# Mixture of experts: the down projection as three f32r products with features on the partitions

## What was changed

- down(e) now has the output features on the partitions and the 512 tokens moving. Its operands are split in high and low f32r parts, and it takes three products for each of the 4 blocks of hidden features: 12 products of 512 columns in place of 16 f32 products of 128. The bias is one f32 product for a chunk in place of four.
- ScalarE writes gelu to one f32 tile `h32` (a single buffer) and makes the high part of blocks 0 to 2. VectorE makes the high part of block 3 and all four low parts. W2 is split once, ahead of the loop.
- The gates now vary along the free axis. So they are written to DRAM and read back spread over all 128 partitions (`gall`, 128 x 8 x 512 f32, 2 MB for a chunk), in two buffers. VectorE multiplies and adds in two instructions of 512 elements in place of four of 128.
- The sum is turned back by four transposes of TensorE (`turn_back`), and the end of a chunk (`finish`, `finish_norm`, the store) moves into the next turn. x_turn moves from behind down(0) to behind down(2), and the router product from behind down(3) to behind down(4); VectorE's norm moves from behind e = 0 to behind e = 1, and logits from e = 3 to e = 4.
- h32 and the spread gates lie on the bytes of w1 and w2, which are dead once they are split.

```diff
-        w1, b1, w2 = sb("w1", [P, NX, FE]), sb("b1", [P, NX, NF]), sb("w2", [P, NX, NF, D])
+        b1 = sb("b1", [P, NX, NF])
+        shared = sb("shared", [P, NF * CH + 2 * NE * CH])
+        w1 = shared[:, 0:NX * FE].rearrange("q (e f) -> q e f", e=NX)
+        w2 = shared[:, NX * FE:2 * NX * FE].rearrange("q (e n f) -> q e n f", e=NX, n=NF)
+        h32 = shared[:, 0:NF * CH].rearrange("q (n f) -> q n f", n=NF)
+        gall = [shared[:, (NF + p * NE) * CH:(NF + (p + 1) * NE) * CH].rearrange("q (e f) -> q e f", e=NE) for p in range(2)]
         w1h, w1l = sb("w1_high", [P, NX, FE], F32R), sb("w1_low", [P, NX, FE], F32R)
+        w2h, w2l = sb("w2_high", [P, NX, NF, D], F32R), sb("w2_low", [P, NX, NF, D], F32R)
         xh, xl = two("x_high", [P, CH], F32R), two("x_low", [P, CH], F32R)
         b2, wr = sb("b2", [NX, D]), sb("router_w", [P, NE])
-        x, xT, hT, acc, o = two("x", [P, TC, D]), two("xT", [P, CH]), two("hT", [P, NF, CH]), two("acc", [P, TC, D]), two("out", [P, TC, D])
+        x, xT, o = two("x", [P, TC, D]), two("xT", [P, CH]), two("out", [P, TC, D])
+        hh, hl = two("h_high", [P, NF, CH], F32R), two("h_low", [P, NF, CH], F32R)
...
+        accT, weighed, z = two("accT", [P, CH]), two("weighed", [P, CH]), sb("z", [P, TC, D])
...
+            def spread(c, p):
+                sp.wait_ge(gT_done, c + 1)
+                if isinstance(c, int) and c == 0:
+                    sp.wait_ge(w2l_done, 1)
+                sp.dma_start(scratch_g[p], gT[p][1:NX, :]).then_inc(g_stored[p], 16)
+                sp.wait_ge(g_stored[p], (c - p) * 8 + 16)
+                sp.dma_start(gall[p], scratch_g[p].partition_broadcast(P)).then_inc(g_ready[p], 16)
...
             def body(c, p, front, back):
-                if back:
-                    sp.wait_ge(o_done, c)
-                    sp.dma_start(out[bass.ds((c - 1) * CH, CH), :].rearrange("(t q) f -> q t f", q=P),
-                                 o[1 - p][:]).then_inc(stored[1 - p], 16)
+                if ends(c):
+                    store(c - 2, p)
+                if front:
+                    spread(c, p)
...
                 if e == 0:
                     pe.wait_ge(gT_done, c + 1)
-                wait_if(pe, acc_done, c * NX + e - 1)
-                pe.wait_ge(gelu_done, (c * NX + e) * NF + NF)
+                    if isinstance(c, int) and c == 0:
+                        pe.wait_ge(w2l_done, 1)
+                wait_if(pe, read_done, c * NX + e - 1)
+                if e == 0:
+                    nc.tensor.matmul(flat(ps_o[r]), b2[:], gT[p][:], start=True, stop=False)
+                for f in range(NF):
+                    pe.wait_ge(low_done, (c * NX + e) * NF + f + 1)
+                    nc.tensor.matmul(flat(ps_o[r]), w2h[:, e, f, :], hh[r][:, f, :], start=(e > 0 and f == 0), stop=False)
+                    nc.tensor.matmul(flat(ps_o[r]), w2h[:, e, f, :], hl[r][:, f, :], start=False, stop=False)
+                    last = nc.tensor.matmul(flat(ps_o[r]), w2l[:, e, f, :], hh[r][:, f, :], start=False, stop=(f == NF - 1))
+                last.then_inc(down_done, 1)
+            def turn_back(c, p, routers):
+                pe.wait_ge(acc_done, (c + 1) * NE)
+                pe.wait_ge(logit_done, routers)
                 for t in range(TC):
-                    tok = slice(t * P, (t + 1) * P)
-                    if e == 0:
-                        nc.tensor.matmul(ps_o[r][:, t, :], gT[p][:, tok], b2[:], start=True, stop=False)
-                    for f in range(NF):
-                        last = nc.tensor.matmul(ps_o[r][:, t, :], hT[r][:, f, tok], w2[:, e, f, :],
-                                                start=(e > 0 and f == 0), stop=(f == NF - 1))
-                last.then_inc(down_done, 1)
+                    last = nc.tensor.transpose(ps_r[:, t, :], accT[p][:, t * P:(t + 1) * P], k["ident"][:])
+                last.then_inc(back_done, 1)
...
+                wait_if(pe, z_done, c - 1)
...
+                        if e == 0 and ends(c):
+                            turn_back(c - 2, p, c)
+                        if front and e == 3:
                             x_turn(c, p)
-                        if front and e == 4:
+                        if front and e == 5:
...
+            def high(c, p, e, f):
+                r = (p + e) % 2
+                act.wait_ge(gelu_done, (c * NX + e) * NF + f + 1)
+                nc.scalar.activation(hh[r][:, f, :], h32[:, f, :], ACT.Copy).then_inc(high_done, 1)
             def gelu(c, p, e):
-                r = (p + e) % 2
-                wait_if(act, down_done, c * NX + e - 1)
                 for f in range(NF):
                     act.wait_ge(up_done, (c * NX + e) * NF + f + 1)
-                    nc.scalar.activation(hT[r][:, f, :], flat(ps_h[f]), ACT.Gelu_apprx_tanh, bias=b1[:, e, f:f + 1]).then_inc(gelu_done, 1)
+                    wait_if(act, low_done, (c * NX + e - 1) * NF + f + 1)
+                    nc.scalar.activation(h32[:, f, :], flat(ps_h[f]), ACT.Gelu_apprx_tanh, bias=b1[:, e, f:f + 1]).then_inc(gelu_done, 1)
+                    if f == 0:
+                        wait_if(act, down_done, c * NX + e - 1)
+                    else:
+                        high(c, p, e, f - 1)
...
+                    nc.scalar.activation(w2h[:], w2, ACT.Copy).then_inc(w2h_done, 1)
...
+            def low(c, p, e, f):
+                r = (p + e) % 2
+                if f == NF - 1:
+                    dve.wait_ge(high3_done, c * NX + e + 1)
+                else:
+                    dve.wait_ge(high_done, (c * NX + e) * (NF - 1) + f + 1)
+                nc.vector.tensor_tensor(hl[r][:, f, :], h32[:, f, :], hh[r][:, f, :].bitcast(F32), ALU.subtract).then_inc(low_done, 1)
+            def split(c, p, e):
+                r = (p + e) % 2
+                wait_if(dve, down_done, c * NX + e - 1)
+                for f in range(NF - 1):
+                    if f == NF - 2:
+                        dve.wait_ge(gelu_done, (c * NX + e) * NF + NF)
+                        nc.vector.tensor_copy(hh[r][:, NF - 1, :], h32[:, NF - 1, :]).then_inc(high3_done, 1)
+                    low(c, p, e, f)
+                low(c, p, e, NF - 1)
             def add(c, p, e):
                 r = (p + e) % 2
                 dve.wait_ge(down_done, c * NX + e + 1)
                 if e == 0:
-                    nc.vector.tensor_copy(acc[p][:], ps_o[r][:]).then_inc(acc_done, 1)
+                    wait_if(dve, back_done, c - 1)
+                    nc.vector.tensor_copy(accT[p][:], flat(ps_o[r])).then_inc(read_done, 1)
                     return
-                dve.wait_ge(acc_done, c * NX + e)
-                for t in range(TC):
-                    last = nc.vector.scalar_tensor_tensor(acc[p][:, t, :], ps_o[r][:, t, :], gates[p][:, t, e:e + 1],
-                                                          acc[p][:, t, :], ALU.mult, ALU.add)
-                last.then_inc(acc_done, 1)
+                if e == 1:
+                    dve.wait_ge(g_ready[p], (c - p) * 8 + 16)
+                nc.vector.tensor_tensor(weighed[e % 2][:], flat(ps_o[r]), gall[p][:, e - 1, :], ALU.mult).then_inc(read_done, 1)
+                dve.wait_ge(read_done, c * NX + e + 1)
+                nc.vector.tensor_tensor(accT[p][:], accT[p][:], weighed[e % 2][:], ALU.add).then_inc(acc_done, 1)
             def finish(c, p):
-                dve.wait_ge(acc_done, c * NX + NX)
-                nc.vector.scalar_tensor_tensor(acc[p][:], acc[p][:], SCALE, x[p][:], ALU.mult, ALU.add).then_inc(z_done, 1)
+                dve.wait_ge(back_done, c + 1)
+                nc.vector.scalar_tensor_tensor(z[:], ps_r[:], SCALE, x[p][:], ALU.mult, ALU.add).then_inc(z_done, 1)
                 dve.wait_ge(z_done, c + 1)
-                ln_stats(dve, nc, acc[p], st2[p], mv2[p], stats2_done, c)
+                ln_stats(dve, nc, z, st2[p], mv2[p], stats2_done, c)
+            def finish_norm(c, p):
                 dve.wait_ge(rstd2_ready, c + 1)
                 wait_if(dve, stored[p], (c - p) * 8)
-                ln_norm(nc, o[p], acc[p], mv2[p], rstd2[p]).then_inc(o_done, 1)
+                ln_norm(nc, o[p], z, mv2[p], rstd2[p]).then_inc(o_done, 1)
...
             def body(c, p, front, back):
                 if front:
                     ln_stats(dve, nc, tile_of(x_tok, c), st[p], mv[p], stats_done, c)
                 for e in range(NX):
                     if back:
-                        add(c - 1, 1 - p, e)
-                    if front and e == 0:
+                        split(c - 1, 1 - p, e)
+                        if e >= 1:
+                            add(c - 1, 1 - p, e - 1)
+                    if e == 0 and ends(c):
+                        finish(c - 2, p)
+                    if e == 1 and ends(c):
+                        finish_norm(c - 2, p)
+                    if front and e == 1:
                         norm(c, p)
-                    if front and e == 3:
+                    if front and e == 4:
```

(69 more changed lines are left out.)

## What the kernel has to compute

```python
logits = einsum('btd,ed->bte', x, w_router); probs = softmax(logits)
vals, idx = top_k(probs, 2)
gates = sum(one_hot(idx, 8) * vals[..., None], axis=-2)      # zero for experts not chosen
acc = gelu(x @ Ws1.T + bs1) @ Ws2.T + bs2                    # shared expert
h = gelu(einsum('btd,efd->btef', x, W1) + b1)                # 512 hidden features per expert
y = einsum('btef,edf->bted', h, W2) + b2
acc = acc + einsum('bted,bte->btd', y, gates)
x = layernorm(x + (1 + 2 / 8) ** -0.5 * acc)
```

## Baseline

| what | value |
|---|---|
| median of 3 runs | 2861.44 us |
| the profiled execution, its time | 2862.6 us |
| its span in the profile | 2860.8 us |
| mean granted TensorE clock over the span | 0.955 |
| busy over the span: PE, DVE, ACT | 2557.6, 2094.4, 1685.8 us |
| last stage: first up product to the end | 2338.9 to 2860.8 us |
| one chunk of it, 64.63 us: busy PE, PEld, DVE, ACT | 62.82, 56.64, 17.68, 28.61 us |

### One profiled run, no edit

How to read it: one execution, slowest core, us unless ns; L and a number is a source line. 1 busy time by engine, 2 the same in 40 slices (tenths; PEclk the granted TensorE clock), 3 DMA queues, 4 the chain that set the end, 5 groups by cost and what they waited for, 6 DMA issues and landing times. The chain is left out here.

```text
span 2860.8 us, 46653 instructions
## 1 busy us (share of the span) xinstructions
PE 2557.6 (89%) x14656; PEld 1446.9 (51%) x14656; DVE 2094.4 (73%) x3468; ACT 1685.8 (59%) x2780; POOL 335.1 (12%) x512
## 2 busy tenths in 40 slices
PE   4788888888785579999999999999999969999998
PEld 2111111111553345555555555555555548888888
DVE  5999999999665668888888888888888832222232
ACT  2799999999331145556655566556665534444443
POOL 0000000000332211111110111101111100000000
PEclk7899999999887879999999999999999989999999
DMA  5411011100000011111110101111111010000000
GB/s 158 96 34 31 20 33 33 33 16 1 2 8 9 23 75 51 43 43 40 50 50 35 50 40 50 46 39 50 40 50 43 8 67 5 5 5 5 5 5 8
DMA packets 48231, 100.04 MB, mean 35 GB/s; under 512 B 7005, under 2 KB 24550, under 8 KB 47626
## 3 DMA queue, kind: packets, MB, share of 16 engines
q1 hardware_dynamic: 48138, 98.80, 10.9%
HBM read 37.70 MB, written 10.49 MB: 17 GB/s over the span
## 5 line engine op out<-in xcount | busy, mean ns | idle before, releaser
L357 DVE TENSOR_REDUCE s_neg_max<-s_scores 128x1 f32<-128x1024 f32 x512 | 598.5, 1215 | 41.3 <-PE s_scores L298 33.9
L382 ACT ACTIVATE s_exps<-s_scores,s_neg_max 128x1024 f32<-128x1024 f32 x512 | 568.3, 1112 | 64.2 <-DVE s_neg_max L357 61.2
L1224 ACT ACTIVATE s_exps<-s_scoresT 128x512 f32<-128x512 f32 (+3 forms) x640 | 279.5, 467 | 282.0 <-PE s_scoresT L1103 130.8
L1328 DVE TENSOR_REDUCE s_max<-s_scores 128x1 f32<-128x132 f32 (+7 forms) x512 | 367.4, 754 | 52.9 <-PE s_scores L1076 49.9
L298 PE MATMUL s_scores<-s_q_stack,s_k_stack 96*128 96x512 bf16 x1024 | 317.3, 397 | 86.6 <-ACT s_exps L382 49.2
L1368 DVE TENSOR_TENSOR s_exp_sum<-s_exp_sum,s_exps 128x1024 f32<-128x1024 f32 (+4 forms) x384 | 314.9, 820 | 76.1 <-PE s_outT L1125 65.1
L1601 ACT ACTIVATE s_hT<-s_ps_h,s_b 128x512 f32<-128x512 f32 x288 | 193.0, 688 | 226.9 <-PE s_ps_h L1534 226.1
L1099 PE MATMUL s_scoresT<-s_q,s_kHH 128*128 128x512 f32 (+3 forms) x768 | 322.2, 420 | 2.9
L312 PE MATMUL s_post_acc<-s_exps,s_v_scaled 128*32 128x512 f32 x2048 | 279.8, 620 | 22.5 <-ACT post L372 21.8
L1688 DVE SCALAR_TENSOR_TENSOR s_acc<-s_ps_o,s_gates,s_acc 128x128 f32<-128x128 f32 x256 | 72.1, 345 | 302.7 <-PE s_ps_o L1547 302.7
L298 PEld LDWEIGHTS s_scores<-s_q_stack,s_k_stack 96*128 96x128 bf16 x1024 | 61.4, 98 | 432.4 <-ACT s_exps L382 381.0
(11 more groups left out here) (194 smaller groups left out, 3741.4 us busy)
## 6 DMA issues: line engine op xcount, KB each, us to landing
s_t_sin<-s_t_cos SPq DMA_DIRECT2D x128, 256.0 KB, 2.3
s_h_batch<-hT SPq DMA_DIRECT2D x32, 512.0 KB, 3.3
s_q_stack<-q_parts SPq DMA_DIRECT2D x48, 192.0 KB
s_k_stack<-k_parts SPq DMA_DIRECT2D x48, 192.0 KB
s_w<-qkv_wT SPq DMA_DIRECT2D x32, 192.0 KB, 2.4
k_parts<-s_qk_parts SPq DMA_DIRECT2D x40, 128.0 KB, 2.4
q_parts<-s_qk_parts SPq DMA_DIRECT2D x24, 128.0 KB, 2.4
s_w<-w1T SPq DMA_DIRECT2D x1, 2304.0 KB, 8.6
```

The lines of the kernel that those rows point to most:

```text
L357: nc.vector.tensor_reduce(nm[:, u % RING, h:h + 1], ps[n % RING][:], AX, ALU.max, negate=True).then_inc(max_ready, 1)
L382: nc.scalar.activation(e[:, u % RING, h, :], ps[n % RING][:], ACT.Exp, bias=nm[:, u % RING, h:h + 1], accum_out=den[:, u % RING, h:h + 1]) ...
L1224: nc.scalar.activation(out[:, 0:n_q], stp[r][:, 0:n_q], ACT.Exp, scale=SCALE).then_inc(st_free, 1)
L1328: last = nc.vector.tensor_reduce(dst, src, AX, ALU.max)
```

## Expected

TensorE was taken to bound the stage, busy 62.82 of 64.63 us a chunk. About 11 us less gives near 53.5, waiting makes it 55.5; eight chunks save 73 us, the ends cost about 3: 2791 us, range 2769 to 2817.

## Measured

Run time went down by 2.8%.

The changed kernel takes 2781.38 us (median of 4 runs, 2777.09 to 2782.43) against 2861.41 us before (median of 4). The ratio is 0.972, with a 95% interval of 0.9707 to 0.9733: 80 us less. The profiled execution has a span of 2779.9 us at a mean granted clock of 0.957.

A forecast was written before the change was run, and what follows sets the result against it.

The forecast's parts named there:

- The products: In down(e): twelve products priced like up products, 2.73 us in place of 3.57; nine experts save 7.5 us a chunk.
- The bias and turn_back: In each chunk: about half of four bias pairs at 0.41 us goes, some 0.7 us; turn_back adds about 0.4.
- The gap behind down(0): Where x_turn waits for the norm: moving it two experts later removes most of some 3.5 us a chunk.
- VectorE, the step that failed most: VectorE's added work per expert: about 4.6 us against TensorE's pass of 5.46; some 51 us a chunk with the rest.
- The worry: In each chunk: VectorE's 51 us nearly equals TensorE's sum and comes in bursts, leaving TensorE waiting a microsecond or two.
- The way to a slower kernel: In every pass: ScalarE-VectorE hand-off gaps drop the clock to 1.2 GHz; 102 us a chunk, ending near 3160; slower: 0.05.
- The gates through DRAM: The gates' trip through DRAM in each chunk: should be covered, as the first multiplication comes three passes later.
- The ends: Splitting W2 ahead of the loop and the longer end (two instructions of 512, transposes): cost about 3 us.
- the forecast of 9.2 us less for a chunk: Each chunk of the stage: 55.5 us, 9.2 less than before; eight chunks give 73 us.
- The base of 64.6 us: The one profiled chunk of the kernel before, 64.63 us, from which the forecast took its savings.

## Review

### Why the prediction was right, and where its terms were off

The time fell by 80 us where 70 had been forecast (2791 us, range 2769 to 2817). The main cause was named rightly: TensorE sets the pace of the stage, and the down projection became cheaper for it. The down projection of one expert takes 2.8 us in place of 3.57, and TensorE is busy for 53.78 of 53.88 us in a chunk. Taken apart over the seven chunks between the first and the last bias product, 73.6 us in all: the new order alone gave 17.3 us, the turned layout with f32 products a further 19.9, and the three f32r products in place of f32 a further 36.4. The last is half of it, and it works only together with the second, because with pieces of 128 columns the same products made the kernel 216 us slower than with 512. Cut another way, about 9 of the 73.6 us are a cost of the loop's jump back that the kernel before paid and the changed one hardly does.

Point by point (a pass is the up and the down projection of one expert):

- **The products.** The forecast was 7.5 us a chunk, by pricing a down product like an up product, 0.228 us. Measured: 0.233 us, and 9 x (3.57 - 2.81) = 6.8 us. Close.
- **The bias and turn_back.** Forecast as 0.7 less and 0.4 more. The first down projection with its bias takes 4.05 us in place of 6.02, of which 0.76 are its products: the bias is worth 1.2 us, more than forecast. turn_back takes 0.44, as forecast.
- **The gap behind down(0).** The forecast took 3.5 us of it in every chunk. With the order alone changed, an ordinary chunk shortened by 2.0 us. The window that the price was read from lay in one of the last two chunks, where a low clock followed the gap. In the five chunks ahead of these the gap was 1.8 us and the clock behind it full.
- **VectorE, the step that failed most.** The forecast was 4.6 us a pass and 51 us a chunk, almost TensorE's own sum, and from it a microsecond or two of waiting and 55.5 us a chunk. Measured: 4.07 us a pass, 45.4 us a chunk, and 53.88 us with no waiting in the ordinary chunks. The durations of single records were added up, 0.685 us each, where instructions in a row start 0.60 apart; and the copy of 512 elements takes 0.33. The Trainium skill, page "VectorE: DVE Perf Modes", section "Mode 2×_2P — use both read ports for one tensor", says that fp32 operations with one tensor input in SBUF go at twice the rate of those with two. The trace agrees nearly: 0.33 us for the copy, 0.60 for the subtraction.
- **How near the splitting was.** With the third product left out, the kernel gained 38.5 us and not the 67 that TensorE's share was worth (8 x 8.4), and TensorE began to wait for low parts. The worry was right in kind: the limit of the splitting lies near 49 us a chunk. There VectorE is busy for 45 us, and the rest is waiting between it and ScalarE, so it is the two together.
- **The way to a slower kernel** was that hand-offs between ScalarE and VectorE leave gaps in every pass and halve the clock. It did not come: the granted clock is 1.00 over the chunks.
- **What the forecast did not have: the jump back of the loop.** One chunk of the kernel before took 70.42 us where the ordinary ones took 63.08, and the two behind it 64.7. With the loop written out, the kernel before lost 10 us and all its chunks took 63.07. In the changed kernel that chunk costs 55.23 against 53.88, and writing the loop out gave nothing outside the scatter. With the loop written out in both, the change is worth 71.4 us. Of the 9 us of difference about 6 fall in the layout's 19.9 (68.32 to 60.44 in that chunk, where an ordinary one gave 2.0) and about 3 in the new order's 17.3 (the two chunks of 64.7). The Trainium skill, page "Runtime: NRT & Kernel Launch", section "Instruction fetch mechanics", says that a taken branch to a place outside of what is at hand has to fetch its instructions first. The trace fits it: 4.0 us of standing at the jump, gone with the loop. Why the turned kernel pays less stays open. It is not that it has fewer products: with the f32r products cut in pieces of 128 columns it has 570 matmul records in a chunk, more than the 421 of the kernel before, and TensorE stood for 1.6 us at the jump where the kernel before stood for 4.0.
- **The gates through DRAM** were forecast as covered, and they are: 8.4 us for the 2 MB and no wait for them.
- **The ends.** 3 us were forecast. W2's split hides behind the first products (the first bias product starts at 2346.03 us, before at 2346.41), and the end is 1.1 us longer.

That the forecast of 9.2 us less for a chunk equals what an ordinary chunk gave (63.08 to 53.88) is luck: too much for the gap, 1.5 us, and a wait of 1 to 2 us for VectorE that did not come roughly cancelled each other. The base of 64.6 us was also the true mean of the seven chunks, but only by the accident of the slow one. From that base the changed chunk should have been put at 54.1 on average and not at 55.5, and this is the 10 us that the forecast was short.

### What to carry to other kernels

Replacing an f32 product by three f32r products of split operands pays when the moving operand is long (0.70 us against 0.86 for 512 columns), and loses when it is 128 columns (0.33 us against 0.22), where each record costs 0.11 us whichever type it has. So choose the layout that puts the long axis on the moving side first, and split second. Price the engine that gets the splitting by the distance between starts of instructions in a row, not by single durations, and read a window's price in several turns of a loop before multiplying it.

### What the runs showed of the hardware

- A matmul record of 128 columns took 0.111 us, in f32r and in each half of an f32 product alike; at 512 columns f32r took 0.233 and half an f32 product 0.43. So an f32 product costs 3.7 times an f32r one at 512 columns, and only twice at 128.
- With pieces of 128 columns, the granted clock fell to 0.50 for some microseconds although TensorE had been busy for all of the 6.09 us ahead of it. Windows of that run:

```profile
core 0: us, PE busy (x) PEld busy (x) DVE busy (x) ACT busy (x) POOL busy (x), PEclk, DMA share, GB/s
2427.21:2433.30 6.09, 6.09 (x46) 5.40 (x45) 4.84 (x16) 2.82 (x6) 1.89 (x2) 1.00 0.39 157
2433.30:2434.70 1.40, 1.40 (x8) 1.40 (x7) 0.00 (x0) 0.00 (x0) 0.00 (x0) 0.50 0.00 0
...
2436.10:2440.00 3.90, 3.90 (x10) 3.03 (x11) 2.74 (x9) 1.86 (x3) 0.00 (x0) 0.50 0.23 67
2440.40:2446.00 5.60, 5.60 (x51) 5.54 (x49) 2.75 (x5) 1.97 (x4) 0.00 (x0) 1.00 0.00 0
```

- The same gap of 1.8 us ahead of x_turn was followed by a full clock in five chunks of the kernel before and by a low one in the two chunks behind the loop's jump (0.97 over the chunk, 64.7 us). With the loop written out, all seven gaps were there and all seven chunks ran at a clock of 1.00.
- At the same jump back, the engine that stood was TensorE in the kernel before (4.0 us) and VectorE in the changed one (2.6 us), where TensorE went on and the chunk lost only 1.35 us.
